# Layernorm transposes one column later and two PSUM banks for the router transposes, in an 8-core scan and mixture-of-experts layer

## What was changed

`emitC` now takes the chunk of three columns ago instead of two, with three `xnb` buffers in place of two. The projections, `emitR1` and `emitR2` move one column later with it. In the loop over the routing weights the transposes alternate between the PSUM banks `pb[5]` and `pb[4]`, and each waits for the evacuation of its own bank, two passes back, instead of that of the previous pass. The loop over the columns still ends at `NTCR + 4`.

```diff
--- before.py
+++ after.py
@@ -114,7 +114,7 @@
         ssel = _es.enter_context(nc.sbuf_tensor("ssel", [NEXP, NEXP * 128], BF16))
         sdm = _es.enter_context(nc.sbuf_tensor("sdm", [128, W], F32))
         xln = _es.enter_context(nc.sbuf_tensor("xln", [128, 3, DM], F32))
-        xnb = _es.enter_context(nc.sbuf_tensor("xnb", [128, 2, DM], BF16))
+        xnb = _es.enter_context(nc.sbuf_tensor("xnb", [128, 3, DM], BF16))
         stat = _es.enter_context(nc.sbuf_tensor("stat", [128, 16], F32))
         lgb = _es.enter_context(nc.sbuf_tensor("lgb", [128, 2, 8], F32))
         rt = _es.enter_context(nc.sbuf_tensor("rt", [128, 2, 16], F32))
@@ -412,7 +412,7 @@
                     par = tc % 2
                     par3 = tc % 3
                     xl = xln[:, par3]
-                    xn = xnb[:, par]
+                    xn = xnb[:, par3]
                     negm = stat[:, par * 8 + 1: par * 8 + 2]
                     var = stat[:, par * 8 + 2: par * 8 + 3]
                     sq_ = stat[:, par * 8 + 3: par * 8 + 4]
@@ -430,8 +430,8 @@
                     v3 = ve(lambda e, inv=inv, sq_=sq_: e.reciprocal(inv, sq_),
                             wait=vwl)
                     xwl = [("s_ve", v3)]
-                    if tc >= 2:
-                        xwl.append(("s_te", xnb_free[par]))
+                    if tc >= 3:
+                        xwl.append(("s_te", xnb_free[par3]))
                     v4 = ve(lambda e, xn=xn, xl=xl, negm=negm, inv=inv:
                             e.tensor_scalar(xn, xl, negm, inv, ALU.add, ALU.mult),
                             wait=xwl)
@@ -441,7 +441,7 @@
 
                 def emitC(tc):
                     par = tc % 2
-                    xn = xnb[:, par]
+                    xn = xnb[:, tc % 3]
                     v4 = lnB[tc]
                     bank = pbt[par]
                     tw = [("s_ve", v4)]
@@ -456,7 +456,7 @@
                                             xn[:, dc * 128:(dc + 1) * 128], sI16[:]),
                                 wait=(tw if dc == 0 else ()), inc=(dc in (3, 7)))
                         tvals.append(t_)
-                    xnb_free[par] = tvals[7]
+                    xnb_free[tc % 3] = tvals[7]
                     sc(lambda e, bank=bank, tc=tc:
                        e.copy(xn_fm[:, tc, :, :], bank[:]),
                        wait=[("s_te", tvals[7])])
@@ -581,21 +581,21 @@
                         emitA(col)
                     if 1 <= col <= NTCR:
                         emitB(col - 1)
-                    if 2 <= col < NTCR + 2:
-                        emitC(col - 2)
-                        xn_ready[col - 2] = cnt["s_sc"]
+                    if 3 <= col < NTCR + 3:
+                        emitC(col - 3)
+                        xn_ready[col - 3] = cnt["s_sc"]
                     if not ntc_run:
-                        t5r = (col - 6) // 4
-                        if 0 <= t5r <= 3 and (col - 6) % 4 == 0:
+                        t5r = (col - 7) // 4
+                        if 0 <= t5r <= 3 and (col - 7) % 4 == 0:
                             usp_xn[t5r] = cnt["s_sc"]
                             emit_usp(t5r)
-                        if col == NTCR + 2:
+                        if col == NTCR + 3:
                             usp_xn[4] = cnt["s_sc"]
                             emit_usp(4)
+                        if 6 <= col < NMC + 6:
+                            emitR2(col - 6)
                         if 5 <= col < NMC + 5:
-                            emitR2(col - 5)
-                        if 4 <= col < NMC + 4:
-                            emitR1(col - 4)
+                            emitR1(col - 5)
                 ve_xn_all = cnt["s_ve"]
 
                 if PH < 0: raise _Done()
@@ -612,6 +612,7 @@
                           e.tensor_scalar(difb, wmaxb, 2.0, -1.0, ALU.mult, ALU.add))
                 wt_done = {}
                 bc0_ev = {}
+                sc_tail0 = cnt["s_sc"]
                 for mc in range(NMC):
                     rpar = mc % 2
                     wt = wtm[:, rpar]
@@ -625,16 +626,19 @@
                                        None, ALU.mult))
                     wt_done[rpar] = ve(lambda e, wt=wt, tmp8=tmp8:
                                        e.tensor_add(wt, wt, tmp8))
-                    tbank = pb[5]
+                    tbank = pb[5 - rpar]
                     t6w = [("s_ve", wt_done[rpar])]
-                    if mc >= 1:
-                        t6w.append(("s_sc", router_evac[(mc - 1) % 2]))
+                    if mc < 2:
+                        t6w.append(("s_sc", sc_tail0))
+                    else:
+                        t6w.append(("s_sc", router_evac[rpar]))
                     t6 = te(lambda e, tbank=tbank, wt=wt:
                             e.transpose(tbank[0:8, 0:128], wt, sI32[:]), wait=t6w)
                     r_t6[rpar] = t6
                     router_evac[rpar] = sc(
                         lambda e, mc=mc, tbank=tbank:
-                        e.copy(w_fmb[0:8, mc * 128:(mc + 1) * 128], tbank[0:8, 0:128]),
+                        e.copy(w_fmb[0:8, mc * 128:(mc + 1) * 128],
+                               tbank[0:8, 0:128]),
                         wait=[("s_te", t6)])
                     if mc % 4 == 3:
                         stt = mc // 4
```

## The computation

```python
def attn(x, Wi, bi, Ws, bs, Wo, bo, A, B, C):
    u  = einsum('bsd,nd->bsn', x, Wi) + bi
    sp = einsum('bsd,nd->bsn', x, Ws) + bs
    def step(state, inp):
        u_t, sp_t = inp
        state = tanh(state @ A.T + u_t @ B.T) + sp_t
        return state, state @ C.T
    _, ys = scan(step, zeros, (u, sp))            # over the tokens
    return einsum('bsn,dn->bsd', ys, Wo) + bo

def ffn(x, router_weight, gate_up_proj, gate_up_bias, down_proj, down_bias):
    logits = x @ router_weight                    # 8 experts
    top_vals, top_idx = top_k(logits, 2)
    w = zeros((T, 8)).at[arange(T)[:, None], top_idx].set(softmax(top_vals))
    gu = einsum('th,ehf->tef', x, gate_up_proj) + gate_up_bias
    gate, up = minimum(gu[..., ::2], 7.0), clip(gu[..., 1::2], -7.0, 7.0)
    act = (up + 1.0) * gate * sigmoid(gate * 1.702)
    down = einsum('tei,eih->teh', act, down_proj) + down_bias
    return einsum('te,teh->th', w, down)

xn = layernorm(x)                                 # x: (2, 8192, 1024) float32
y = x + attn(xn, ...) + ffn(xn, ...)
```

## Where the time went without the edit

| what | value |
|---|---|
| time, median of 3 runs | 1670.61 us (1668.9 to 1670.88) |
| the profiled execution's own time | 1668.93 us |
| its span on the slowest core | 1667.4 us (cores 1663.8 to 1667.4) |
| TensorE (PE) busy | 1484.4 us, 89% |
| VectorE (DVE) busy | 902.3 us, 54% |
| ScalarE (ACT) busy | 560.4 us, 34% |

### Its profile

How to read it: one execution, slowest core, us unless ns; L and a number is a source line. 1 busy time by engine, 2 the same in 40 slices (tenths; PEclk the granted TensorE clock), 3 DMA queues, 4 the chain that set the end, 5 groups by cost and what they waited for, 6 DMA issues and landing times.

```text
span 1667.4 us, 25901 instructions; the slowest of 8 cores (1663.8 to 1667.4 us)
## 1 busy us (share of the span) xinstructions
PE 1484.4 (89%) x6998; PEld 669.3 (40%) x6998; DVE 902.3 (54%) x2133; ACT 560.4 (34%) x1013; POOL 120.9 (7%) x230
## 2 busy tenths in 40 slices
PE   0434998899999999999999999999999999999974
PEld 0221444324444444444444444444444444444432
DVE  3454666634566446644664466446654665366544
ACT  2442233450455035503550255125511552155200
POOL 2000000000000000000000000000000000000011
PEclk9766999959999999999999999999999999999995
DMA  5410112102222212222222122212222222222058
GB/s 120 110 51 1 16 31 33 26 1 39 32 39 39 44 27 39 39 45 32 39 39 43 28 39 40 44 26 39 39 45 32 39 39 45 32 39 39 14 103 225
DMA packets 36314, 74.66 MB, mean 45 GB/s; under 512 B 4864, under 2 KB 4864, under 8 KB 36176
## 3 DMA queue, kind: packets, MB, share of 16 engines
q0 software_dynamic: 31424, 55.71, 22.0%
q1 hardware_dynamic: 4752, 17.30, 3.0%
HBM read 120.10 MB, written 8.39 MB: 77 GB/s over the span
## 4 chain that ended last, share of the span: by engine, by line
PE 82%; DVE 5%; DMA 5%; ACT 4%; issue 3%; DVEq 0%; ACTq 0%; POOL 0%; POOLq 0%; SPq 0%
PE pb L287 27%; PE pb L864 26%; PE pb L277 24%; DMA xres<-xm 2%; DVE etu L313 1%; PE pb L734 1%; DMA y<-otm 1%; PE pb L739 1%; ACT et L326 1%; PE pb L481 1%; DVE acc L880 1%; PE pb L691 1%; DVE otm L798 1%; DVE etg L318 1%; PE pb L493 1%
## 5 line engine op out<-in xcount | busy, mean ns | idle before, releaser
L277 PE MATMUL pb<-xn_fm,wgu 128*128 128x512 bf16 x2048 | 496.3, 383 | 1.7 <-ACT wbc L654 1.0
L287 PE MATMUL pb<-xn_fm,wgu 128*128 128x512 bf16 x2048 | 489.6, 379 | 0.0
L864 PE MATMUL pb<-act_w,wdb_ 128*128 128x512 bf16 x2048 | 450.1, 382 | 6.8 <-DVE acc L880 5.9
L880 DVE TENSOR_TENSOR acc<-acc,pb 128x512 bf16<-128x512 bf16 x256 | 176.0, 688 | 276.4 <-PE pb L864 274.5
L864 PEld LDWEIGHTS pb<-act_w,wdb_ 128*128 128x128 bf16 x2048 | 200.8, 98 | 252.9 <-issue 16.1
L277 PEld LDWEIGHTS pb<-xn_fm,wgu 128*128 128x128 bf16 x2048 | 197.8, 99 | 239.4 <-issue 17.3
L287 PEld LDWEIGHTS pb<-xn_fm,wgu 128*128 128x128 bf16 x2048 | 197.3, 98 | 229.4 <-issue 2.7
L307 ACT CAST etu<-pb 128x512 bf16<-128x512 f32 x224 | 131.3, 586 | 255.9 <-PE pb L287 255.9
L326 ACT ACTIVATE et<-etg 128x512 bf16<-128x512 bf16 x256 | 161.2, 630 | 66.0 <-DVE etg L318 32.0
L305 ACT CAST etg<-pb 128x512 bf16<-128x512 f32 x224 | 131.3, 586 | 91.1 <-PE pb L277 90.2
L321 DVE TENSOR_SCALAR etu<-etu,sbu 128x512 bf16<-128x512 bf16 x256 | 91.8, 359 | 111.4 <-ACT etu L307 105.4
(11 more groups left out here) (105 smaller groups left out, 529.1 us busy)
## 6 DMA issues: line engine op xcount, KB each, us to landing
wgu<-Wg POOLq DMA_DIRECT2D x64, 256.0 KB, 3.5
wgu<-Wu POOLq DMA_DIRECT2D x64, 256.0 KB, 3.5
wdb_<-Wd POOLq DMA_DIRECT2D x64, 256.0 KB, 3.5
xln<-xm SPq DMA_DIRECT2D x16, 512.0 KB, 3.8
y<-otm SPq DMA_DIRECT2D x16, 512.0 KB, 5.1
xres<-xm POOLq DMA_DIRECT2D x16, 256.0 KB, 5.9
xln<-xw SPq DMA_DIRECT2D x1, 512.0 KB, 4.8
sWiT<-WiT POOLq DMA_DIRECT2D x1, 256.0 KB, 6.3
```

Of the source, the lines that this page charges most:

```text
L277: e.matmul(bg_[:, 0:STW], wgu[:, 2 * par, dc, :], rhs, start=(dc == 0), stop=(dc == NDC - 1)),
L287: e.matmul(bu2[:, 0:STW], wgu[:, 2 * par + 1, dc, :], rhs, start=(dc == 0), stop=(dc == NDC - 1)),
L864: e.matmul(bk[:, 0:STW], wdb_[:, par, ic, :], act_w[:, ic, stt * STW:(stt + 1) * STW], start=(ic == 0), stop=(ic == NDC - 1), skip_group_c ...
L880: e.tensor_add(acc[:, fc, stt * STW:(stt + 1) * STW], acc[:, fc, stt * STW:(stt + 1) * STW], bk[:, 0:STW]),
```

## Forecast, written ahead of the run

The front end ahead of the expert stage (start about 166 us, work unchanged) was taken to pass its gain to the end: 5.5 + 2.9 + 1 = 9.4 us off 1670.6 gives 1661.2, set to 1661.5 for late x loads, range 1657 to 1666.

## Measured

New time over old: 0.9971, so close to no change.

The changed kernel takes 1664.97 us (median of 18 runs) beside 1670.63 us for the kernel before in the same comparison. The ratio is 0.9971, with a 95% interval of 0.9962 to 0.9979: 4.8 us faster (3.5 to 6.3). The ratio, unlike the medians, leaves disturbed runs out. The forecast was 1661.5 us (1657 to 1666), 9.1 us faster: the time lies inside the range, the gain is about half of the forecast one.

What follows compares the result with a forecast made beforehand.

Steps and rivals of the forecast that it cites:

- One more column of layernorm in the wait for the constants: At the start, while TensorE waits 19.50 us for constants, the later router step lets one more layernorm column be done: 5.5 us.
- Early transposes at the second and third projection: At the projection columns, transposes of a column-old normalization are done early, so ScalarE's copy waits less: about 1.8 and 1.1 us.
- The router loop with two PSUM banks: In the 4.49 us router loop groups, the wait for the previous evacuation goes: 0.3 us per group, 1 us in all.
- Its work behind the last normalization is the same as before: At the end of the column loop, one column is added but work after the last normalization stays unchanged; no loss counted.
- The time to the constants: Before the first router matmul, the last constant was put at 40.8 us, with no change counted for it.
- The granted clock: From the expert stage to the kernel's end, the front end's gain carries through unless this clock changes; no size given.

## Looking back

### Why the prediction was right in direction and too large in size

The main cause of the measured gain is the one that was forecast: when the constants land, VectorE has begun five normalizations on every core instead of four, so that one column of layernorm less, 5.5 us, is left behind them. The prediction named three gains, 9.4 us in sum, and took the rest of the kernel as unchanged. The kernel became only 4.8 us faster. Between the landing of the constants and the first expert matmul the mean of the cores fell from 125.1 to 117.4 us, 7.7 us; the constants landed 1.8 us later, and the stretch behind the first expert matmul became 1.6 us longer.

- **One more column of layernorm in the wait for the constants, forecast 5.5 us: right.** With the router steps alone put back one column, and with them the point where TensorE meets that wait, the first projection came 12.83 us behind the constants instead of 7.36, which is 5.5 us. This is shown in the distances and not in the kernel's time: that kernel's last router steps end a column earlier, so that 2.3 us of the 5.5 are left at the first expert matmul (119.6 beside 117.4 us), its constants landed 1.3 us earlier, and its ratio of 0.9975 (0.9964 to 0.9986) can't be told from 0.9971.
- **Early transposes at the second and third projection, forecast 1.8 and 1.1 us: right.** The distances fell by 1.8 and 1.2 us. With the transposes alone put back they were 28.3 and 27.7 us, where the kernel before has 28.0 and 27.5 and the changed one 26.2 and 26.3.
- **The router loop with two PSUM banks, forecast 1 us: right for the loop, not for the kernel.** The loop fell from 19.31 to 18.23 us. But the two banks alone, put into the kernel before, gave a ratio of 1.0001 (0.9992 to 1.0010). There the first eight scan steps took 13.5 instead of 12.9 us, so that about half of the loop's gain is gone: the granted clock rose no earlier (40.2 us behind the fourth projection with and without the second bank, on cores that took the same time from there to the loop), so that the 1.1 us were spent at half clock. The other half, 0.5 us, is within what the mean span of the cores scatters over 12 and 15 executions (1667.2 and 1667.3 us), and stays open.
- **"Its work behind the last normalization is the same as before": this step failed.** ScalarE now reaches the copy of the logits earlier, and that copy waits for the buffer that VectorE's best-two operations of two chunks earlier still read. The copy of the last transposes stands behind it in ScalarE's order. On all eight cores the last normalization starts 4.32 us ahead of the fourth projection, where it was 3.47 us: 0.85 us. With four logit buffers it was 3.47 us again on every core, the fourth projection came 20.1 us behind the third instead of 21.2, and the wait was gone.
- **The time to the constants was taken as fixed: this step failed too, and it is the largest miss.** The extra column pulls an eighth x load of 0.5 MB ahead of the last constants. The constants landed at 38.6 us in the mean of the cores before and at 40.4 after. Over all profiled executions, each a mean of eight cores, four with seven loads ahead have 38.6, 38.6, 39.1 and 38.9, and four with eight loads have 40.4, 40.4, 40.0 and 40.0: about 1.4 us between the two groups, and no overlap; the other 0.4 us of the 1.8 lie within each group's scatter. Holding that one load back brought 38.9 us, which is the experiment on this cause; as it then came late for ScalarE, the kernel was not measurably faster (ratio 0.9967 beside 0.9971). The Trainium skill, DMA: Bandwidth & Descriptors, section Issuing engines are not separate DMA queues, says that DMAs of different issuing engines run on the same 16 DMA engines and interleave; these runs agree with it, for the x loads are issued by SyncE and the constants by GpSimd.
- **The granted clock was named only as a reservation.** Here it cost time. After the change most cores run more of the third projection at half clock. From its first matmul to its result on VectorE it takes 7.9 us in the mean instead of 7.2, 8.4 us on the slowest core and 6.8 on another. The windows below are 2 us each: before, on its slowest core, where the third projection starts at 104.46 us, and after, where it starts at 103.55.

```profile
106.00:108.00 2.00, 2.00 (x6) 0.73 (x5) 0.98 (x2) 0.00 (x0) 0.00 (x0) 0.50 0.00 0
108.00:110.00 2.00, 1.94 (x9) 0.59 (x6) 0.00 (x0) 0.69 (x1) 0.00 (x0) 0.94 0.76 231
```

```profile
105.00:107.00 2.00, 2.00 (x6) 0.69 (x5) 1.40 (x4) 0.00 (x0) 0.00 (x0) 0.50 0.29 113
107.00:109.00 2.00, 2.00 (x6) 0.67 (x5) 0.97 (x2) 0.69 (x1) 0.00 (x0) 0.50 0.00 0
109.00:111.00 2.00, 1.10 (x4) 0.29 (x2) 0.00 (x0) 0.69 (x1) 0.00 (x0) 0.87 0.00 0
```

  The rise of the clock (third figure from the right) comes 4 us behind the projection's start before and 6 us after. With the transposes alone put back the projection took 7.1 us again, and with the router steps alone put back 6.9, so that the loss hangs on where the columns put the projection; no run isolates what moved the rise.

The account, in means of the cores of the two profiled executions: -5.5 -3.0 -1.1 = -9.6 us of gains; +0.85 for the logit copy, +0.7 for the clock in the third projection, +1.8 for the constants, +0.6 for the clock in the first scan steps and +0.35 in one later group of scan steps make +4.3. Together that is -5.3; the spans of the profiled executions differ by -4.3. That it comes close to the -4.8 of the kernel's time is partly luck, for the two are not of one kind. Over all executions that the ratios rest on the mean of the cores fell from 1666.9 and 1667.3 us (two chips) to 1660.4 us, by 6.5 to 6.9 and not by 4.3, partly because the profiled execution before had fewer cores than usual with the long way from the fourth projection to the router loop: three of eight, where the granted clocks on record point to seven of ten (19.5 instead of 17.2 us, 0.7 us in the mean of the cores). The metric is the slowest core, and that lay 3.6 us above the mean after and 3.1 and 2.4 us above it in two sets of executions before. The scatter of the constants' landing may be the reason; no run tests it. The 0.35 us come in every kernel with the columns moved (10.6 instead of 10.3 us for the same eight scan steps, on all cores), where VectorE idles 0.53 us before one operation instead of 0.17; why is open. The last 0.6 us behind the scan are within what the profiled executions scatter there (means of 1342.5 to 1344.5 us).

### What to carry to other kernels

Where in-order engines meet a fixed wait, such as the landing of constants, moving the first instruction that waits one pipeline stage later gains a whole stage at that wait, 5.5 us here. But look at what is left of it at the end of the pipeline, 2.3 us at the first expert matmul here, and count what the additional run-ahead pulls with it, such as loads that share the DMA engines with the very thing that is waited for, and follow the engine that is set free to its next wait. A gain in a lightly loaded stretch ahead of dense matmuls is only certain once the granted clock behind it has been compared: 1.1 us gained in the router loop brought the matmuls behind it forward, but not the rise of the clock, and half of it was lost. And one profiled execution may be a quick one of its kernel; the granted clocks of all cores in the other executions tell.

### What the runs showed of the hardware that was not expected

- In the same stretch of the same kernel the cores fall into groups by the granted clock: in the kernel before, the fourth projection to the router loop took 17.2 to 17.3 us on five cores and 19.5 us on three, in an execution whose cores span only 1663.8 to 1667.4 us. The two groups can be told apart by a core's mean granted clock over the whole span (0.942 to 0.943 against 0.944 to 0.946), and in the other executions of that kernel the group with the lower clock is the larger one, 83 of 120 and 107 of 152 cores.
- The time from the first expert matmul over the first eight scan steps goes with how far behind that matmul the granted clock rises: 12.6 us where it rose 3.3 us behind it (router steps put back), 12.9 at 4.0 us (before), 13.1 at 4.5 us (columns moved, one bank), and 13.5 to 13.6 at 5.3 to 5.5 us (the five other kernels with two banks, the whole change among them), in means of the cores.
- The landing of the last constants scatters by core within one execution from 36.9 to 40.9 us before and from 38.1 to 44.0 us after, so that one core's timeline can't show an effect of 1.4 us, while the mean of eight cores in several executions can.
